# First convolutions in F(4,3) form: partial sums in seeded PSUM banks, end rows completed by products, relu taken from PSUM

**Trace summary.** The page is one execution under the profiler, slowest core; times in us unless marked ns, Lnnn a source line. Parts: engine busy times, 40 slices in busy tenths (PEclk is TensorE's granted clock), DMA queues, the critical chain, the costliest instruction groups (busy, mean ns, idle before and its releaser), DMA issues.

```text
span 196.4 us, 3045 instructions; the slowest of 8 cores (195.1 to 196.4 us)
## 1 busy us (share of the span) xinstructions
PE 190.0 (97%) x1020; PEld 153.0 (78%) x1020; DVE 172.6 (88%) x360; ACT 95.7 (49%) x173; POOL 9.6 (5%) x78
## 2 busy tenths in 40 slices
PE   6999999999999999999999999999999998999993
PEld 3479988888889989888888879998978787754430
DVE  0399998999999999899999999979999999998540
ACT  2430435582544132249224363514089999993363
POOL 7100100000000000001000000100000000000000
PEclk9999999999999999999999999999999999999999
DMA  5890000000000000000000000000000000001243
GB/s 121 217 307 16 2 5 0 0 0 0 3 2 0 0 0 5 0 0 0 0 0 0 3 0 2 0 0 3 0 2 3 0 0 5 0 0 50 85 154 141
DMA packets 2607, 5.53 MB, mean 28 GB/s; under 512 B 288, under 2 KB 288, under 8 KB 2592
## 3 DMA queue, kind: packets, MB, share of 16 engines
q1 hardware_dynamic: 2448, 5.07, 8.1%
q10 hardware_dynamic: 144, 0.27, 0.8%
HBM read 3.25 MB, written 2.10 MB: 27 GB/s over the span
## 4 chain that ended last, share of the span: by engine, by line
PE 97%; issue 1%; DVE 0%; ACT 0%
PE ps L970 49%; PE ps L945 25%; PE ps L1003 5%; PE ps L1050 4%; PE ps L1044 4%; PE ps L977 3%; PE ps L1016 2%; PE ps L933 2%; PE ps L984 2%; PE ps L1033 0%; ACT x_stage L630 0%; PE ps L1025 0%; PE ps L1030 0%; PE ps L1027 0%; DVE g L868 0%
## 5 line engine op out<-in xcount | busy, mean ns | idle before, releaser
L970 PE MATMUL ps<-planes,w_planes 128*128 128x256 f32 (+1 forms) x432 | 97.4, 382 | 0.0
L970 PEld LDWEIGHTS ps<-planes,w_planes 128*128 128x128 f32 x432 | 80.3, 188 | 14.7 <-issue 1.0
L535 ACT ACTIVATE ts<-ps,first_w 128x429 f32<-128x429 f32 (+1 forms) x15 | 8.9, 616 | 27.8 <-PE ps L945 27.8
L945 PE MATMUL ps<-x_high,w_high 128*128 128x430 f32 (+1 forms) x84 | 19.7, 370 | 0.0
L546 ACT ACTIVATE m<-ps 128x528 f32<-128x528 f32 x18 | 11.0, 609 | 15.5 <-PE ps L970 15.5
L945 PE MATMUL ps<-x_high,w_low 128*128 128x430 f32 (+1 forms) x84 | 18.5, 355 | 0.0
L945 PE MATMUL ps<-x_low,w_high 128*128 128x430 f32 (+1 forms) x84 | 18.4, 354 | 0.0
L945 PEld LDWEIGHTS ps<-x_high,w_high 128*128 128x128 f32 x84 | 15.7, 188 | 1.3 <-issue 0.6
L945 PEld LDWEIGHTS ps<-x_high,w_low 128*128 128x128 f32 x84 | 15.7, 188 | 0.5
L945 PEld LDWEIGHTS ps<-x_low,w_high 128*128 128x128 f32 x84 | 15.7, 188 | 0.5
L727 DVE TENSOR_TENSOR stepped<-ts 128x1056 f32<-128x1056 f32 x12 | 15.0, 1252 | 0.0
(11 more groups left out here) (130 smaller groups left out, 268.3 us busy)
## 6 DMA issues: line engine op xcount, KB each, us to landing
out<-x_stage SPq DMA_DIRECT2D x8, 256.0 KB, 2.1
xs<-in_x SPq DMA_DIRECT2D x7, 264.0 KB, 8.1
rest_w<-in_rest_in SPq DMA_DIRECT2D x1, 672.0 KB, 8.9
first_w<-in_first_in SPq DMA_DIRECT2D x1, 385.0 KB, 6.5
xs<-in_x ACTq DMA_DIRECT2D x1, 264.0 KB, 7.0
```

The source lines that it names most:

```text
L535: nc.scalar.activation(ts[i][:, 1 + first:1 + end, :].rearrange("p r s -> p (r s)"), ps[:, CONV_BANK["conv", s, i, c], 0:(end - first) * P ...
L945: last = mm(ps[:, CONV_BANK[step], 0:count], w1_part[w][:, r, slot, :], x_part[x][i][:, at:at + count], start=n == 0, stop=n == len(terms) ...
L970: last = mm(to, w_planes[k][:, plane, P * slot:P * (slot + 1)], tile[:, :, at:at + width], start=slot == 0 and not adds, stop=slot == 1, s ...
```

**Starting point.**

| what | before |
|---|---|
| time, median of 3 runs | 198.37 us (198.22 to 198.66) |
| time of the profiled execution | 198.17 us |
| its span, slowest core | 196.4 us (cores 195.1 to 196.4) |
| TensorE (PE) busy | 190.0 us, 97% |
| VectorE (DVE) busy | 172.6 us, 88% |
| ScalarE (ACT) busy | 95.7 us, 49% |
| granted TensorE clock | 1.00 in all 40 slices |

**Computes.**

```python
for _ in range(3):
    t = relu(conv(x, w1) + b1)
    x = x + 1/3 * (conv(t, w2) + b2)
x = relu(x)
q, k, v = split(qkv_w @ x)                 # 8 heads of 8 channels
k, v = layernorm(k), layernorm(v)          # over a head's 8 channels
kv = einsum("bhnd,bhne->bhde", k, v) / N
u = gelu(o1_w @ (q @ kv + x))
out = gelu(o2_w @ u + x)
```

**Change tried.** F(4,3) first convolutions (k = 0) now follow the form of the second ones. Pair p = 0 is planes 1 and 3. ScalarE copies it both to SBUF ("drainx") and to a pair of PSUM banks ("seed"), where p = 1 (planes 0 and 2) is added. VectorE writes rows 0 and 3 without their last term to another pair of banks ("tips"), and p = 2 is added to them there by TensorE. ScalarE takes the relu of rows 1 and 2 from SBUF ("relu_m") and of rows 0 and 3 from PSUM ("relu_e"). In the tail, "squares" is done before the copy of k and v, VectorE's "deviation" waits for the square alone, and the three instructions of "normalise" are separate steps. All three orders are new, and six warm matmuls in the tail are four.

```diff
-SEED_BANKS = (4, 7, 5, 6)
+SEED_BANKS = (4, 5, 6, 7)
 LATE_SEEDS = 2
-PAIR_PLANES = {0: ((0, 1), (2, 3), (4, 5)), 1: ((1, 3), (0, 2), (4, 5))}
+PAIR_PLANES = ((1, 3), (0, 2), (4, 5))
...
 def seeded_product(step):
-    return step[0] == "prod" and step[1] == 1 and step[5] > 0
+    return step[0] == "prod" and step[5] > 0
...
+    at = 0
+    for step in seeds:
+        number = len(SEED_BANKS) if step[2] < LAST else LATE_SEEDS
+        count = 2 if step[1] == 0 else 1
+        at += at % number % count
+        places = [SEED_BANKS[(at + n) % number] for n in range(count)]
...
                 elif kind == "seed":
...
+                    if stage[0] == 0:
+                        nc.scalar.activation(to, taken, ACT.Copy).then_inc(seeded, 1)
...
+                    if kind == "relu_m":
+                        act.wait_ge(z_made, Z_MADE["merge", *stage])
+                        taken = z[Z_TILE[stage]][:, ROWS_OF[kind], 0:COLUMNS[0]]
+                    else:
+                        act.wait_ge(conv_ready, CONV_READY["prod", *stage, 2])
+                        taken = pair_of("prod", *stage, 2)
...
-                vec.tensor_tensor(both, pluses, minuses, ALU.add).then_inc(summed, 1)
-                dve.wait_ge(summed, 2 * n - 1)
-                vec.scalar_tensor_tensor(minuses, minuses, -2.0, both, ALU.mult, ALU.add).then_inc(summed, 1)
...
+                vec.scalar_tensor_tensor(minuses, tile[:, 0:2, 0:width], -2.0, sums_bank, ALU.mult, ALU.add
+                                         ).then_inc(summed, 1)
+                wait_z(stage)
+                if stage[0] == 1:
+                    vec.scalar_tensor_tensor(to[:, 0], sums_bank[:, 1], 0.5, pluses, ALU.mult, ALU.add)
                 vec.scalar_tensor_tensor(to[:, 2], sums_bank[:, 1], 2.0, pluses, ALU.mult, ALU.add
                                          ).then_inc(summed, 1)
                 dve.wait_ge(summed, 2 * n - 1)
+                last = vec.tensor_tensor(to[:, 1], minuses[:, 0], minuses[:, 1], ALU.add)
...
+            def tips(step):
+                stage = step[1:]
+                tile, width = m[M_TILE[stage]], COLUMNS[0]
+                to = pair_of("prod", *stage, 2)
+                dve.wait_ge(conv_ready, CONV_READY["prod", *stage, 1])
+                dve.wait_ge(m_drained, M_DRAINED["drainu", *stage])
+                for before in CONV_AFTER["prod", *stage, 2]:
+                    wait_free(dve, before)
+                vec.scalar_tensor_tensor(to[:, 0], pair_of("prod", *stage, 1)[:, 1], 0.5, tile[:, 2, 0:width],
+                                         ALU.mult, ALU.add).then_inc(tips_begun, 1)
+                dve.wait_ge(summed, 2 * Z_MADE["merge", *stage] - 1)
+                vec.scalar_tensor_tensor(to[:, 1], tile[:, 4, 0:width], 4.0, tile[:, 3, 0:width], ALU.mult, ALU.add
+                                         ).then_inc(tips_made, 1)
...
             def ends(step):
...
-                if k == 0:
-                    dve.wait_ge(m_drained, M_DRAINED["drain", *stage, 2])
-                    vec.tensor_tensor(rows, rows, m[M_TILE[stage]][:, 4:6, :], ALU.add).then_inc(z_ended, 1)
-                    return
...
             def products(step):
...
+                adds = seeded_product(step)
+                if tipped_product(step):
+                    pe.wait_ge(tips_made, TIPS_MADE["tips", *stage])
+                elif adds:
                     pe.wait_ge(seeded, SEEDED[("seed", *stage) if p == 1 else ("xseed", s, i, h)])
```

More of the change, by code:

```diff
@@ L94 @@
-    outer.0.0 project.1.2 fold.0.0 warm.0.256 fold.0.1 warm.1.256 warm.2.256 fold.0.2 warm.3.256 fold.0.3 warm.4.256
-    warm.5.256 up.0.0 up.0.1 outer.1.0 up.0.2 down.0.1 down.0.0 outer.1.1 outer.1.2 outer.1.3 fold.1.0 up.0.3 fold.1.1
-    fold.1.2 down.0.3 fold.1.3 down.0.2 up.1.0 up.1.1 down.1.0 down.1.1 up.1.3 up.1.2 down.1.3 down.1.2
+    conv.0.0.0 conv.0.0.1 conv.0.0.3 conv.0.0.2 prod.0.0.1.1.0 prod.0.0.1.0.0 prod.0.0.1.1.1 conv.0.0.4 prod.0.0.1.0.1
+    prod.1.0.0.0.0 prod.0.0.1.1.2 prod.1.0.0.0.1 prod.0.0.1.0.2 prod.1.0.0.1.0 prod.1.0.0.0.2 prod.1.0.0.1.1
@@ new lines @@
+    prod.1.0.1.1.0 prod.1.0.0.1.2 prod.1.0.1.1.1 prod.1.0.1.0.0 prod.1.0.1.0.2 prod.1.0.1.0.1 prod.1.0.1.1.2 conv.1.0.1
+    conv.1.0.0 conv.1.0.2 prod.0.1.1.1.0 prod.0.1.1.0.0 prod.0.1.1.1.1 prod.0.1.1.0.1 conv.1.0.3 conv.1.0.4
+    prod.0.1.1.0.2 prod.0.1.1.1.2 prod.1.1.0.0.0 prod.1.1.0.1.0 prod.1.1.0.0.1 prod.1.1.0.1.1 prod.1.1.1.0.0
+    prod.1.1.0.1.2 prod.1.1.1.1.0 prod.1.1.0.0.2 prod.1.1.1.0.1 prod.1.1.1.0.2 prod.1.1.1.1.2 prod.0.2.0.1.0
+    prod.1.1.1.1.1 prod.0.2.0.1.1 conv.2.1.0 prod.0.2.0.0.0 prod.0.2.0.1.2 prod.0.2.0.0.1 conv.2.1.1 prod.0.2.0.0.2
@@ new lines @@
+    conv.2.1.2 conv.2.1.3 prod.1.2.0.1.0 prod.1.2.0.0.0 prod.1.2.0.1.1 prod.1.2.0.1.2 conv.2.1.4 project.0.3
+    prod.1.2.0.0.1 prod.1.2.1.0.0 project.0.2 prod.1.2.0.0.2 prod.1.2.1.0.1 prod.1.2.1.1.0 project.0.1 prod.1.2.1.0.2
+    prod.1.2.1.1.1 project.0.0 project.1.1 prod.1.2.1.1.2 project.1.0 outer.0.3 outer.0.1 project.1.3 project.1.2
+    outer.0.2 outer.0.0 warm.0.256 fold.0.0 warm.1.256 fold.0.1 warm.2.256 fold.0.2 warm.3.256 fold.0.3 outer.1.1
+    up.0.0 up.0.1 down.0.0 outer.1.3 outer.1.2 outer.1.0 up.0.2 fold.1.0 down.0.1 fold.1.1 fold.1.2 down.0.2 fold.1.3
@@ L97 @@
+    up.0.3 up.1.1 up.1.0 down.1.1 up.1.3 down.0.3 down.1.0 up.1.2 down.1.3 down.1.2
 """)
 ACT_ORDER = steps_of("""
[L99 to L112, removed]
@@ L113 @@
-    root.0.0 relu_x.1.3 squares.1.0 relu_x.1.2 squares.1.3 root.1.1 squares.1.2 root.1.0 root.1.3 root.1.2 tg gelu.0.0
-    gelu.0.1 finish.0.0 gelu.0.2 finish.0.1 gelu.0.3 finish.0.3 finish.0.2 gelu.1.0 gelu.1.1 finish.1.0 finish.1.1
-    gelu.1.3 gelu.1.2 finish.1.3 finish.1.2
+    x_high.0.0.0 w1_high x_high.0.0.1 ts x_high.0.0.2 relu_t.0.0.0 x_high.0.0.3 relu_t.0.0.3 relu_t.0.0.1 relu_t.0.0.2
+    seed.0.0.1.1 seed.0.0.1.0 drainx.0.0.1.1 drainu.0.0.1.1 drainx.0.0.1.0 relu_t.0.0.4 relu_m.0.1.1 drainu.0.0.1.0
@@ new lines @@
+    drainx.1.0.0.0 seed.1.0.0.0 xseed.0.0.0 relu_e.0.1.1 drainu.1.0.0.0 relu_m.0.1.0 relu_e.0.1.0 seed.1.0.0.1
+    drainx.1.0.0.1 xseed.0.0.1 x_high.1.0.0 drainu.1.0.0.1 xseed.0.1.1 seed.1.0.1.1 drainx.1.0.1.1 xseed.0.1.0
+    drainu.1.0.1.1 seed.1.0.1.0 x_high.1.0.3 x_high.1.0.2 x_high.1.0.1 drainx.1.0.1.0 drainu.1.0.1.0 relu_t.1.0.1
+    relu_t.1.0.0 relu_t.1.0.2 seed.0.1.1.1 drainx.0.1.1.1 seed.0.1.1.0 drainx.0.1.1.0 drainu.0.1.1.1 drainu.0.1.1.0
+    relu_m.1.1.0 relu_m.1.1.1 relu_t.1.0.3 relu_t.1.0.4 relu_e.1.1.0 relu_e.1.1.1 seed.1.1.0.0 seed.1.1.0.1
@@ new lines @@
+    drainu.1.1.0.0 xseed.1.0.1 drainx.1.1.0.1 drainu.1.1.0.1 xseed.1.0.0 drainx.1.1.0.0 drainx.1.1.1.0 xseed.1.1.0
+    seed.1.1.1.0 drainx.1.1.1.1 seed.1.1.1.1 xseed.1.1.1 drainu.1.1.1.0 seed.0.2.0.1 x_high.2.1.0 drainu.0.2.0.1
+    drainu.1.1.1.1 drainx.0.2.0.1 relu_t.2.1.0 x_high.2.1.1 drainx.0.2.0.0 seed.0.2.0.0 relu_m.2.0.1 drainu.0.2.0.0
+    relu_e.2.0.1 x_high.2.1.3 x_high.2.1.2 relu_m.2.0.0 relu_t.2.1.1 relu_e.2.0.0 relu_t.2.1.3 relu_t.2.1.2
+    drainx.1.2.0.1 seed.1.2.0.1 xseed.2.0.1 drainu.1.2.0.1 drainx.1.2.0.0 seed.1.2.0.0 relu_x.0.3 xseed.2.0.0
@@ new lines @@
+    relu_t.2.1.4 squares.0.3 relu_x.0.2 drainu.1.2.0.0 drainx.1.2.1.0 seed.1.2.1.0 squares.0.2 root.0.3 root.0.2
+    drainu.1.2.1.0 relu_x.0.1 xseed.2.1.0 relu_x.0.0 seed.1.2.1.1 squares.0.1 drainx.1.2.1.1 root.0.1 xseed.2.1.1
+    relu_x.1.0 drainu.1.2.1.1 relu_x.1.1 squares.0.0 squares.1.1 root.0.0 relu_x.1.3 squares.1.0 relu_x.1.2 root.1.1
+    squares.1.3 squares.1.2 root.1.0 root.1.3 root.1.2 tg gelu.0.0 finish.0.0 gelu.0.1 gelu.0.2 finish.0.1 finish.0.2
+    gelu.1.1 gelu.1.0 gelu.0.3 finish.1.1 finish.0.3 gelu.1.3 finish.1.0 gelu.1.2 finish.1.3 finish.1.2
@@ L123 @@
[L123 to L131, removed]
+    x_low.0.0.0 w1_low x_low.0.0.1 w1_planes x_low.0.0.2 x_low.0.0.3 spread.0.0.1.0 spread.0.0.1.1 w2_planes
@@ new lines @@
+    spread.1.0.0.0 merge.0.0.1.1 tips.0.0.1.1 spread.1.0.0.1 merge.0.0.1.0 tips.0.0.1.0 merge.1.0.0.0 update.0.0.0
+    spread.1.0.1.1 ends.1.0.0.0 spread.1.0.1.0 merge.1.0.0.1 x_low.1.0.0 ends.1.0.0.1 update.0.0.1 merge.1.0.1.1
+    x_low.1.0.1 merge.1.0.1.0 x_low.1.0.2 update.0.1.0 ends.1.0.1.1 ends.1.0.1.0 update.0.1.1 spread.0.1.1.1
+    x_low.1.0.3 spread.0.1.1.0 spread.1.1.0.0 merge.0.1.1.1 merge.0.1.1.0 rest tips.0.1.1.0 tips.0.1.1.1 spread.1.1.0.1
+    spread.1.1.1.0 spread.1.1.1.1 merge.1.1.0.1 merge.1.1.0.0 update.1.0.1 update.1.0.0 ends.1.1.0.1 ends.1.1.0.0
@@ new lines @@
+    spread.0.2.0.1 merge.1.1.1.0 ends.1.1.1.0 update.1.1.0 x_low.2.1.0 spread.0.2.0.0 merge.0.2.0.1 tips.0.2.0.1
+    merge.1.1.1.1 x_low.2.1.1 ends.1.1.1.1 update.1.1.1 merge.0.2.0.0 tips.0.2.0.0 x_low.2.1.2 x_low.2.1.3
+    spread.1.2.0.1 spread.1.2.0.0 spread.1.2.1.0 merge.1.2.0.1 ends.1.2.0.1 update.2.0.1 spread.1.2.1.1 merge.1.2.0.0
+    deviation.0.3 deviation.0.2 update.2.0.0 ends.1.2.0.0 product.0.3 product.0.2 merge.1.2.1.0 inverse.0.3 inverse.0.2
```

(148 more changed lines are left out.)

97 lines of the change are left out of this document (20 added, 77 removed).

**Effect.** The kernel needs nearly the same time, 0.38% more.

The changed kernel takes 199.12 us (median) against 198.37 us: 1.0038 times the kernel before, with a 95% interval of 1.002 to 1.0055. It is slower by 0.4%, and the time lies outside the range of the prediction. Some executions, of the kernel before too, ran 4 to 29 us longer than the rest, in the last two experiments about half of them; they are left out of every number here.

A forecast was written before the change was run, and what follows sets the result against it. The prediction took TensorE to bound the kernel, with VectorE close behind. From 198.37 us it took 1.5 us for the convolutions and 1.0 us for the tail, giving 195.9 us, between 193.6 and 198.3 us.

The forecast's parts named there:

- TensorE bounds the kernel: Whole kernel: TensorE's chain holds 97% of the span, and the change leaves every product and direct matmul in place.
- VectorE loses 8.5 us: First convolutions: the four-plane sum and third-pair addition go, 703 and 706 ns six times each, of VectorE's 172.6 us.
- the reading of what TensorE loses in the convolutions: Direct matmuls and products: slower than the best piece's rate, losing 0.7, 1.2 and 0.7 us, 2.6 us together.
- The 1.5 us: Convolutions: the part of TensorE's supposed 2.6 us loss expected back once VectorE has less work.
- a longer chain over pairs of banks: First convolutions: TensorE waits 1.5 us at each of three, giving about 200.4 us; slower by over 0.2% had chance 0.14.
- About 1.0 us: Tail: gain from an earlier deviation and separate normalise steps, where VectorE is busy 9.86 of 10 us, TensorE 9.27.
- the two dropped warm matmuls only filled waits: Tail: the two dropped warm matmuls did no more than fill waits, supporting the gain of about 1.0 us there.

The follow-up runs named there:

- the last two experiments: The changed kernel with its first two ScalarE and VectorE steps put back, 198.43 us; and that kernel with the tail of before, 200.09 and 200.31 us.

**Why the prediction was wrong.**

The kernel was to become 2.5 us faster and became 0.4% slower. The gain did not come, because TensorE was not losing the time in the convolutions that it was to get back. The main cause of the measured loss is the order of the first two steps on ScalarE and VectorE. ScalarE's first wait became the one for the image's first piece, and its first table load, 1.28 us, moved from 1.25 us to behind that wait, to 8.20 us on the slowest core. In the profiled execution TensorE then came 0.85 us late to its fourth step on four of eight cores, and the slowest core sets the time. With only these two steps put back, the changed kernel took 198.43 us, 0.9988 (0.9974 to 1.0003) times the kernel before; with only these two steps swapped, the kernel before took 1.0031 (1.002 to 1.0043) times its time. With the new order kept and only the table load moved early by a tiny copy ahead of it, 184.0 to 184.1 us passed between first and last matmul on every core instead of up to 184.9, so the load is what the order costs. The prediction did not look at the start at all.

Point by point:

- "TensorE bounds the kernel" held. Cutting VectorE's work by 6.4 us in the kernel before (most columns of two sums are left out), with everything else as it was, moved the time by 0.1% (0.9988, 0.9978 to 0.9997), 0.24 us.
- That VectorE loses 8.5 us held: 9.0 us were measured.
- The step that failed is the reading of what TensorE loses in the convolutions: 2.6 us in two pieces of 72 direct matmuls (13.82 and 14.24 us) and one of 48 products (11.22 us), of which 1.5 were to come back. It took a piece of 18 direct matmuls in 3.27 us as the rate for all. That piece is the last chunk of an image, with 12 rows and 396 columns; the others have 13 rows and 430 columns. The timeline of the kernel before has it in its shape column:

```profile
64.79 1.34 PE L945 MATMUL ps<-x_high,w_high 128*128 128x430 f32 x6
65.97 1.34 PE L945 MATMUL ps<-x_low,w_high 128*128 128x430 f32 x6
67.15 1.32 PE L945 MATMUL ps<-x_high,w_low 128*128 128x430 f32 x6
68.31 3.79 PE L970 MATMUL ps<-planes,w_planes 128*128 128x264 f32 x16
71.74 1.45 PE L945 MATMUL ps<-x_high,w_high 128*128 128x396 f32 x6
```

  The chunk of 430 columns took 3.52 us from 64.79 to 68.31, which is the steady rate. Three such chunks and one of 3.27 make 13.8 us: the piece of 13.82 had lost nothing. The other piece, 14.24 us, is four chunks of 430 columns, as the groups by shape from 120 to 160 us show (6 matmuls of each pass to a chunk):

```profile
L945 PE MATMUL ps<-x_high,w_low 128*128 128x430 f32 x24 | 5.4, 359 | 0.0
```

  Four chunks make 14.08 us, so it had lost 0.16. Products have the same trap: the rate of the long piece mixed 256 and 264 columns. The 48 products all have 264; 16 of that shape took 3.62 us, which makes 10.86 for 48, so the 11.22 had lost 0.36 and not 0.7. All in all 0.5 us were lost instead of 2.6. With 6.4 us less work on VectorE these pieces kept their lengths, 13.80, 11.22 and 14.25 us. The 1.5 us did not exist.
- In their place the convolutions lost 1.2 us. With the changed convolutions alone, start and tail as before, 185.5 us passed between first and last matmul against 184.2, and the kernel took 200.1 to 200.3 us against 198.6. The prediction named this way, a longer chain over pairs of banks, and priced it at 1.5 us at each of three convolutions: right in kind, over three times too dear, and mostly at another place. Held against the steady spacing of chunks and products, about 0.5 us of the 1.2 had gone by 97 us on core 0 of the changed kernel, in small pieces; 0.5 went at 98 to 102 us, where TensorE waited for a second convolution's seed that stood in ScalarE's order behind a 3.4 us wait for VectorE. At the edge of the last step, where two halves share two banks, a first convolution's seed waited 5.3 us, but TensorE lost 0.6 us there, and the kernel before loses 0.5 us there too. That the chain is the cause, rather than the new order of the products around it, was not separated: the run has both.
- "About 1.0 us" from the tail was in the right direction and too small: 1.6 us. It was read from the stretch of 160 to 170 us, where VectorE was full, and did not come there: up to the fold of the first image the tail took as long as before (33.90 us, 33.83 before). It came behind it. It cannot be had alone: with the changed tail on the old convolutions TensorE waited 1.9 us for planes, and the kernel took 200.58 us. That the two dropped warm matmuls only filled waits held: they took 0.96 us on core 0, and VectorE had finished what the next "up" step needs at 172.53 us, 0.13 us before that step began. In the changed kernel the first normalise of the second image is done earlier (165.5 us after the first matmul, 167.3 before), and an outer product of 0.62 us, which has to be done anyway, stands in that wait, which is also 0.34 us shorter. That is 1.0 of the 1.6 us; another 0.3 us is a wait for VectorE's copy of the outer product, which is gone. How much of it the earlier deviation, the separate normalise steps or the new order of TensorE gives was not separated.

Without the start, -1.6 us in the tail, +1.2 in the convolutions and +0.2 in small rests between them make -0.2 us from first to last matmul, instead of -2.5. The start adds 0.85 us on the late cores. The Trainium skill, page "Perfetto Trace Analysis", section "Optimization Strategies", says to optimize the engines that block the critical path while the matmul engine idles. The runs here agree from the other side: VectorE was 88% busy but hardly on the critical path, and 6.4 us less of its work bought 0.24 us.

**What to carry to other kernels.**

Before calling a stretch of matmuls slow, compare it with one of the same shape, columns included: the difference between 396 and 430 columns alone was 8%, 0.25 us a chunk, and over the seven full chunks of the two pieces it made 1.75 of the 1.9 us that were taken for loss. When a hand-written order changes, read its first steps as well: here the first step on ScalarE decided whether the table load hid behind the input's DMA, and that was worth 0.85 us. And when work is taken off an engine that does not bound the kernel by letting PSUM banks carry partial sums, ask who frees the banks: here the convolutions lost 1.2 us with 7.4 us less on VectorE.

**What the runs showed of the hardware that was not expected.**

- With a tiny copy and its wait added on ScalarE to the changed kernel, an 8 KB instruction fetch began at 195.10 us instead of 198.31, inside the last store. The span then ended 4.2 us after the last activation instead of 2.4 and the kernel took 1.0068 times the kernel before, although first to last matmul took only 184.0 to 184.1 us. All eight cores had such a fetch in their last store; where it took 1.4 to 1.9 us the end came 4.0 to 4.5 us after the last activation, and where it took 0.3 to 1.0 us, 3.35 to 3.6. That the fetch held the store up is the likeliest reading; it was not tried by itself, beyond that the same repair without added instructions ended as usual and took 198.43 us.
- In the kernel before with the changed tail alone, after one wait of 1.9 us for VectorE, the granted clock fell to its lower level (1.2 GHz) on three of eight cores that all had the same wait. Means of 0.74 and 0.92 in two stretches of 5 us come to 3.4 us at half (0.26 and 0.08 of 5 us, doubled); it cost those cores 1.6 us. The other five stayed at 2.4 GHz. In three more executions of the same kernel five or six cores show the same lower mean clock (0.988 to 0.991).
